# The unmasked attention of a transformer block rewritten: 32-row strips, paired maxima, constant waits, result in SBUF

**Trace summary.** The page is one execution under the profiler, slowest core; times in us unless marked ns, Lnnn a source line. Parts: engine busy times, 40 slices in busy tenths (PEclk is TensorE's granted clock), DMA queues, the critical chain, the costliest instruction groups (busy, mean ns, idle before and its releaser), DMA issues. The chain is left out here.

```text
span 2500.3 us, 44151 instructions
## 1 busy us (share of the span) xinstructions
PE 2251.1 (90%) x13136; PEld 1398.2 (56%) x13136; DVE 1644.8 (66%) x3593; ACT 1248.9 (50%) x2333; POOL 597.7 (24%) x616
## 2 busy tenths in 40 slices
PE   5659999989999975659999999999999879999998
PEld 3235555555555535425555555555555369998997
DVE  3468886877868835768777777777777223444443
ACT  2215554544545540125666566666666635555554
POOL 0006775866767770110000000000000000000000
PEclk8759998999989977758999999999999979999999
DMA  6751131131113004740111101011100120011100
GB/s 184 243 135 43 48 78 45 48 81 45 48 50 77 14 19 174 285 131 5 42 39 35 31 31 35 31 49 34 35 31 10 39 90 22 31 35 35 31 9 14
DMA packets 66698, 153.92 MB, mean 62 GB/s; under 512 B 8508, under 2 KB 26052, under 8 KB 65924
## 3 DMA queue, kind: packets, MB, share of 16 engines
q1 hardware_dynamic: 66440, 150.75, 20.4%
HBM read 87.54 MB, written 62.91 MB: 60 GB/s over the span
## 5 line engine op out<-in xcount | busy, mean ns | idle before, releaser
L893 DVE TENSOR_REDUCE f_part_max<-f_ps_w 128x1 f32<-128x512 f32 x1024 | 633.5, 682 | 165.0 <-PE f_ps_w L693 165.0
L872 ACT ACTIVATE f_probs<-f_ps_s 128x512 f32<-128x512 f32 x1024 | 535.6, 603 | 311.9 <-PE f_ps_s L746 309.1
L872 ACT ACTIVATE a_probs<-a_ps_s 128x512 f32<-128x512 f32 (+3 forms) x768 | 352.7, 491 | 393.2 <-PE a_ps_s L748 247.2
L893 DVE TENSOR_REDUCE a_part_max<-a_ps_w 128x1 f32<-128x512 f32 (+3 forms) x768 | 386.4, 549 | 131.2 <-PE a_ps_w L695 104.3
L693 PE MATMUL f_ps_w<-f_many,f_one 96*128 96x512 f32 x1024 | 425.2, 433 | 26.5 <-DMA f_many<-k2h 26.5
L746 PE MATMUL f_ps_s<-f_one,f_many 100*128 100x512 f32 x1024 | 423.9, 426 | 5.6 <-issue 4.8
L593 POOL TENSOR_TENSOR a_sums<-a_sums,a_probs 128x512 f32<-128x512 f32 (+3 forms) x384 | 375.5, 1009 | 29.7 <-ACT a_probs L872 29.0
L746 PEld LDWEIGHTS f_ps_s<-f_one,f_many 100*128 100x128 f32 x1024 | 191.5, 191 | 251.1 <-ACT f_probs L872 138.4
L746 PE MATMUL a_ps_s<-a_many,a_one 97*128 97x512 f32 (+3 forms) x768 | 312.4, 427 | 17.1 <-issue 11.4
L693 PE MATMUL a_ps_w<-a_one,a_many 96*128 96x512 f32 (+3 forms) x768 | 297.8, 427 | 31.1 <-DMA a_one<-k1h 20.8
L766 PE MATMUL f_ps_o<-f_probs,f_v 128*32 128x512 f32 x2048 | 273.6, 606 | 0.5 <-ACT f_probs L872 0.5
(11 more groups left out here) (184 smaller groups left out, 2264.5 us busy)
## 6 DMA issues: line engine op xcount, KB each, us to landing
a_many<-q1h SPq DMA_DIRECT2D x32, 512.0 KB, 6.7
q1h<-q_hi SPq DMA_DIRECT2D x16, 512.0 KB, 2.7
q1l<-q_lo SPq DMA_DIRECT2D x16, 512.0 KB, 4.0
a_many<-q1l SPq DMA_DIRECT2D x16, 512.0 KB, 8.6
y<-a_y SPq DMA_DIRECT2D x32, 256.0 KB, 2.0
m_y<-y SPq DMA_DIRECT2D x4, 2048.0 KB, 8.0
v<-m_v_ext SPq DMA_DIRECT2D x4, 2048.0 KB, 8.2
f_v<-v SPq DMA_DIRECT2D x16, 512.0 KB, 3.4
```

Of the source, the lines that this page charges most:

```text
L872: nc.scalar.activation(probs[:, k % NP, j, lo:HALF], ps_s[:, (GH * k + j) % NS, lo:HALF], ACT.Exp, scale=scale).then_inc(exp_done, 1)
L893: dve.reduce_max(part_max[:, i, j, kk:kk + 1], ps_w[:, bank, 0:width], AX.X).then_inc(work_free, 1)
```

**Timings so far.**

- Median of 3 runs: 2499.61 us (2499.11 to 2506.88)
- Span of the profiled execution: 2500.3 us (of its own time nothing is recorded but this span)
- PE busy: 2251.1 us (90%)
- DVE busy: 1644.8 us (66%)
- ACT busy: 1248.9 us (50%)
- POOL busy: 597.7 us (24%)
- Unmasked attention, 1250 to 1500 us: PE, DVE, ACT busy: 247.5, 195.9, 157.6 us of 250, granted clock 0.99
- Value products (L766): 2048 instructions: mean 606 ns each, 273.6 us busy in all
- Experts, 2200 to 2500 us: PE, DVE, ACT busy: 286.2, 128.1, 161.9 us of 300, granted clock 0.98

**Task.**

```python
# x: (4, 1024, 128) float32
x = x + layernorm(attn1(layernorm(x)))         # causal, 16 heads of 64, keys and values from a latent of 32
x = x + layernorm(ffn_block(layernorm(x)))
# inside ffn_block (H = 16 heads of HD = 8, no mask):
q = rope(x @ Wq + bq); k = rope(x @ Wk + bk); v = x @ Wv + bv
scores = einsum('bhqd,bhkd->bhqk', q, k) / sqrt(8)
attn = softmax(scores, axis=-1)                # 4 x 16 heads, each 1024 x 1024
ao = einsum('bhqk,bhkd->bhqd', attn, v)
x1 = layernorm(x + ao @ Wo + bo, g1, be1)
gate = softmax(x1 @ Wg + bg), top 2 of 8 experts, renormalised
y = sum_e gate_e * (gelu(x1 @ W1[e] + b1[e]) @ W2[e] + b2[e])
return layernorm(x1 + y, g2, be2)
```

**Modification.** The unmasked attention has its own function, attend_full. The three 8-row parts of a head's queries and keys stand in that head's own 32 partitions (rows 32j to 32j+23, and the negated maximum in row 32j+24), so a product runs over 24 or 25 rows. Max units come in pairs of heads, into two PSUM banks, with one maximum over both. There are two such pairs of banks and three banks for scores (before: three and four single banks). The program is unrolled and waits on constants. The turned maxima are copied by ScalarE and placed by DMA. The result is transposed and divided in that form, without the spread by GpSimd and the second transposition, and stays in SBUF; the experts transpose it (turn_y), copy it, and multiply by an unpadded Wo.

```diff
         attend(nc, "a", True, s["q1h"], s["q1l"], s["k1h"], s["k1l"], s["v1"], s["y1"],
                float(HD1) ** -0.5, t, c)
         prepare_second(nc, t, s, c)
-        attend(nc, "f", False, s["q2h"], s["q2l"], s["k2h"], s["k2l"], s["v2"], s["y2"],
-               float(HD2) ** -0.5, t, c)
+        attend_full(nc, t, s, c)
         experts(nc, t, s, c)
...
+def attend_full(nc, t, s, c):
+    HR = 32
+    KM = 3 * HD2
+    KS = KM + 1
+    STEPS = GROUPS * NC * NT
+    HALVES = GROUPS * NC
+    UPH = 16
+    EARLY = 3
+    LEAD = UPH + 2 * EARLY
+    UNITS = HALVES * UPH
+    NB, NP, NS, NW = 3, 4, 3, 2
+    ORDER = (2, 3, 0, 1)
+    scale = float(HD2) ** -0.5
+    AT_DEN, AT_TURN = 2, NT - EARLY
+    NLOAD = 6
+
+    queue = [("max", u) for u in range(UPH)] + [("turn", 0)] + [("max", u) for u in range(UPH, LEAD)]
+    for n in range(STEPS):
+        queue += [("max", u) for u in (2 * n + LEAD, 2 * n + LEAD + 1) if u < UNITS]
+        if n % NT == AT_DEN and n >= NT:
+            queue.append(("den", n // NT - 1))
+        if n % NT == AT_TURN and n // NT + 1 < HALVES:
+            queue.append(("turn", n // NT + 1))
+    queue.append(("den", HALVES - 1))
+    place = {item: w for w, item in enumerate(queue)}
...
+        q = [sb(f"q{i}", [P, L], F32R) for i in range(NB)]
+        k = [sb(f"k{i}", [P, L], F32R) for i in range(NB)]
+        v = [sb(f"v{i}", [P, NT, GH * R]) for i in range(NB)]
+        rows = sb("rows", [GH, 2, HALF])
+        probs = sb("probs", [P, NP, GH, HALF])
+        raw = sb("raw", [P, 2, HALF])
+        rec = sb("rec", [P, 2, 4, GH])
+        part_max = sb("part_max", [P, 2, 4, GH, NC])
+        neg_max = sb("neg_max", [P, 2, 4, GH])
+        ps_m = ctx.enter_context(nc.psum_tensor("f_ps_m", [P, NW, 2, HALF], F32))
+        ps_s = ctx.enter_context(nc.psum_tensor("f_ps_s", [P, NS, HALF], F32))
+        ps_o = ctx.enter_context(nc.psum_tensor("f_ps_o", [P, HALF], F32))
...
+        @block.sync
+        def _(sp):
+            def load_operands(g):
+                buf = g % NB
+                for dst, parts in ((q[buf], (s["q2h"], s["q2h"], s["q2l"])), (k[buf], (s["k2h"], s["k2l"], s["k2h"]))):
+                    for n, src in enumerate(parts):
+                        for j in range(GH):
+                            sp.dma_start(dst[HR * j + HD2 * n:HR * j + HD2 * (n + 1), :].bitcast(F32),
+                                         src[g, j * HD2:(j + 1) * HD2, :]).then_inc(operands_in[buf], 16)
+
+            def load_v(g):
+                sp.dma_start(v[g % NB][:, :, :], s["v2"][g].rearrange("p t j r -> p t (j r)")).then_inc(v_in[g % NB], 16)
+
+            def place_max(h):
+                g, ch = divmod(h, NC)
+                sp.wait_ge(turn_taken, h + 1)
+                for j in range(GH):
+                    sp.dma_start(q[g % NB][HR * j + KM:HR * j + KS, ch * HALF:(ch + 1) * HALF].bitcast(F32),
+                                 rows[j:j + 1, h % 2, :]).then_inc(max_in, 16)
...
+        @block.tensor
+        def _(pe):
+            def wait_bank(w):
+                if w >= NW:
+                    kind, number = queue[w - NW]
+                    pe.wait_ge(taken[kind], number + 1)
+
+            def max_pair(u):
+                h, i, kk, pair = unit(u)
+                g, ch = divmod(h, NC)
+                buf = g % NB
+                w = place["max", u]
+                if u % (NC * UPH) == 0:
+                    pe.wait_ge(operands_in[buf], 16 * GH * NLOAD * (g // NB + 1))
+                wait_bank(w)
+                at = slice((4 * ch + i) * P, (4 * ch + i + 1) * P)
+                for jj in range(2):
+                    j = 2 * pair + jj
+                    last = pe.matmul(ps_m[:, w % NW, jj, :], q[buf][HR * j:HR * j + KM, at],
+                                     k[buf][HR * j:HR * j + KM, kk * HALF:(kk + 1) * HALF], start=True, stop=True)
+                last.then_inc(max_made, 1)
+
+            def turn_max(h):
+                w = place["turn", h]
+                pe.wait_ge(neg_ready, h + 1)
+                wait_bank(w)
+                for i in range(4):
+                    last = pe.transpose(ps_m[0:GH, w % NW, 0, i * P:(i + 1) * P], neg_max[:, h % 2, i, :],
+                                        c["ident"][:, :])
+                last.then_inc(turn_made, 1)
+
+            def turn_raw(h):
+                w = place["den", h]
+                pe.wait_ge(raw_ready, h + 1)
+                wait_bank(w)
+                for i in range(4):
+                    last = pe.transpose(ps_m[:, w % NW, 0, i * P:(i + 1) * P], raw[:, h % 2, i * P:(i + 1) * P],
+                                        c["ident"][:, :])
+                last.then_inc(den_made, 1)
+
+            def scores(n, pos):
+                g, h, kt = n // (NC * NT), n // NT, n % NT
+                buf, ch, j = g % NB, h % NC, ORDER[pos]
+                m = GH * n + pos
+                if m >= NS:
+                    pe.wait_ge(exp_done, m - NS + 1)
+                pe.matmul(ps_s[:, m % NS, :], k[buf][HR * j:HR * j + KS, kt * P:(kt + 1) * P],
+                          q[buf][HR * j:HR * j + KS, ch * HALF:(ch + 1) * HALF],
+                          start=True, stop=True).then_inc(scores_ready, 1)
+
+            def values(n):
+                g, h, kt = n // (NC * NT), n // NT, n % NT
+                buf = g % NB
+                pe.wait_ge(exp_done, GH * (n + 1))
+                if n % (NC * NT) == 0:
+                    pe.wait_ge(v_in[buf], 16 * (g // NB + 1))
+                if kt == 0 and h > 0:
+                    pe.wait_ge(raw_ready, h)
+                for j in range(GH):
+                    last = pe.matmul(ps_o[R * j:R * j + R, :], v[buf][:, kt, j * R:(j + 1) * R],
+                                     probs[:, n % NP, j, :], start=kt == 0, stop=kt == NT - 1)
+                last.then_inc(pv_done, 1)
+
+            for u in range(UPH):
+                max_pair(u)
+            turn_max(0)
+            for u in range(UPH, LEAD):
+                max_pair(u)
+            for n in range(STEPS):
+                if n % NT == 0:
+                    pe.wait_ge(max_in, 16 * GH * (n // NT + 1))
+                for half in range(2):
+                    u = 2 * n + LEAD + half
+                    if u < UNITS:
+                        max_pair(u)
+                    scores(n, 2 * half)
+                    scores(n, 2 * half + 1)
+                if n % NT == AT_DEN and n >= NT:
+                    turn_raw(n // NT - 1)
+                if n % NT == AT_TURN and n // NT + 1 < HALVES:
+                    turn_max(n // NT + 1)
+                if n > 0:
+                    values(n - 1)
+            values(STEPS - 1)
+            turn_raw(HALVES - 1)
+
+        @block.scalar
+        def _(act):
+            def take_raw(h):
+                act.wait_ge(pv_done, NT * (h + 1))
+                if h >= 2:
+                    act.wait_ge(den_made, h - 1)
+                nc.scalar.copy(raw[:, h % 2, :], ps_o[:, :]).then_inc(raw_ready, 1)
+
+            def take_turned(h):
+                act.wait_ge(turn_made, h + 1)
+                if h >= 2:
+                    act.wait_ge(max_in, 16 * GH * (h - 1))
+                nc.scalar.copy(rows[:, h % 2, :].bitcast(F32R), ps_m[0:GH, place["turn", h] % NW, 0, :]).then_inc(turn_taken, 1)
+
+            take_turned(0)
+            for n in range(STEPS):
+                if n >= NP:
+                    act.wait_ge(pv_done, n - NP + 1)
+                for pos, j in enumerate(ORDER):
+                    m = GH * n + pos
+                    act.wait_ge(scores_ready, m + 1)
+                    nc.scalar.activation(probs[:, n % NP, j, :], ps_s[:, m % NS, :], ACT.Exp,
+                                         scale=scale).then_inc(exp_done, 1)
+                if n % NT == 0 and n > 0:
+                    take_raw(n // NT - 1)
+                if n % NT == AT_TURN and n // NT + 1 < HALVES:
+                    take_turned(n // NT + 1)
+            take_raw(HALVES - 1)
+
+        @block.gpsimd
+        def _(pool):
+            for i in range(NB):
+                pool.memset(k[i][:, :].bitcast(F32), 1.0).then_inc(filled, 1)
+
+        @block.vector
+        def _(dve):
+            def take_max(u):
+                h, i, kk, pair = unit(u)
+                dve.wait_ge(max_made, u + 1)
+                dve.reduce_max(part_max[:, h % 2, i, 2 * pair:2 * pair + 2, kk], ps_m[:, place["max", u] % NW, :, :],
+                               AX.X).then_inc(max_taken, 1)
+                if u % UPH == UPH - 1:
+                    dve.wait_ge(max_taken, u + 1)
+                    if h >= 2:
+                        dve.wait_ge(turn_made, h - 1)
+                    dve.tensor_reduce(neg_max[:, h % 2, :, :], part_max[:, h % 2, :, :, :], AX.X, ALU.max,
+                                      negate=True).then_inc(neg_ready, 1)
+
+            def divide(h):
+                g, ch = divmod(h, NC)
+                b, gg = divmod(g, NG)
```

(139 more changed lines are left out.)

**After the run.** Change in run time: +6.7%.

The kernel became slower: 2671.71 us median of 4 runs (2662.54 to 2672.27) against 2500.82 us of the kernel before; ratio 1.0669, 95% interval 1.0648 to 1.0691.

What follows compares the result with a forecast made beforehand. TensorE, coupled to VectorE, was taken to bound the unmasked attention. Savings of 164 us (steps), 19 us (opening maxima), about 15 us (experts' product) and part of an 11.37 us wait, about 200 us, gave 2300 us, range 2225 to 2405 us.

Steps and rivals of the forecast that it cites:

- TensorE bounds the stage, coupled to VectorE: Unmasked attention before the change: TensorE, working in order and coupled to VectorE, sets the step of 3.34 us.
- then VectorE becomes the limit: Unmasked attention: TensorE work falls from about 3.1 to about 2 us per step, leaving VectorE's maxima, perhaps 2.3 us, as limit.
- Products on different strips overlap: Unmasked attention: consecutive products on different 32-row strips run beside each other, cutting TensorE work to about 2 us per step.
- they do not overlap: Rival for unmasked attention: row strips do not overlap, TensorE keeps about 3.15 us per step; about 2420 us, no separate chance.
- A step of 2.7 us: Unmasked attention: each of 256 steps takes 2.7 us instead of 3.34 us, some coupling remaining.
- this term: Unmasked attention: the shorter step, 0.64 us saved in each of 256 steps, 164 us in all.
- its step of 3.9 us: Unmasked attention if the clock falls to 0.5: value products 2.1 us, others about 1.6 us; kernel about 2580 us.
- the strongest way: Unmasked attention: gaps in TensorE's work lower the clock from 0.99 to 0.5; about 2580 us; chance of slower 0.04.
- the rival: Slower-kernel case in unmasked attention: gaps halve TensorE's clock, step about 3.9 us, kernel about 2580 us; chance of slower 0.04.
- The smaller terms: Outside the step: 19 us from opening maxima, about 15 us from the experts' first product, part of an 11.37 us wait.
- The opening maxima of half a group: Start of unmasked attention: maxima of half a group instead of a whole one go first, saving 19 us.
- Constant waits: Unrolled program waiting on constants: priced at nothing.

**Why the prediction was wrong.**

**The main cause of the measured outcome is TensorE's clock, and it fell because the score and maximum products became narrow: 24 and 25 rows of the array instead of 96 and 100.** In the unmasked attention the granted clock was 0.99 before (2.4 GHz) and 0.56 on average after, mostly 0.50 (1.2 GHz). Three runs show the cause from three sides:

- The change with two blank products (weights of zeros, 128 rows, the result unchanged) added in seven of eight steps took 2362.2 us, at a clock of 0.99 in the stage, against 2671.7 us for the change as it is.
- The change with the strips alone undone, products over 96 and 100 rows again, took 2444.8 us, at a clock of 1.00.
- The kernel before, with its score and maximum products cut to 24 and 25 rows and nothing else changed, took 3032.9 us, at 0.55. It leaves out the low parts, one head in four and the maxima. That it works on other numbers does not explain its clock: the change itself, which leaves nothing out, stood at 0.56, and in the first of these runs products with weights of zeros brought the clock back.

Point by point:

**"TensorE bounds the stage, coupled to VectorE" held; "then VectorE becomes the limit" did not.** With the clock halved TensorE bound it harder: value products, unchanged in code, took 1.94 us instead of 1.06 us a step, and VectorE waited 1.81 us of each 4.16 us. At full clock VectorE worked 2.36 us of a step of 2.71 us and still waited 0.35 us for TensorE, and TensorE waited 0.53 us for ScalarE to free one of the three score banks. So the coupling was there, but it ran through ScalarE too. That a fourth score bank would shorten the step is not shown.

**"Products on different strips overlap" held.** At full clock seven of them ran within 0.76 us, where the eight of a step took 2.15 us before. The rival "they do not overlap", at 2420 us, priced what the change with its strips undone came near, 2444.8 us. The Trainium skill's page "TensorE: Matmul & The Clock Gate" (Part 3) states this overlap, 3.07 times for four row tiles; the trace agrees on the overlap, and no run here measures four tiles by themselves.

**"A step of 2.7 us" held only at full clock.** In the change's own short stretches at full clock a step took 2.71 us. With the blank products the mean was 2.89 us, because two steps in eight hold a transposition and took 3.44 us each where the others took 2.70 to 2.76 us. Counted as the prediction counts, from the end of the opening maxima over 256 steps, that kernel took 2.98 us a step, so even at full clock this term was worth 97 us instead of 164 us. That is the size by which it missed; the kernel as a whole took 2362 us instead of 2300 us, since the experts gained more than expected. Two slips of the prediction's arithmetic change little: its rows give 3.36 us a step before, not 3.34 (5 us in the sum), and its step of 3.9 us with its other terms adds up to about 2610 us, not 2580 us.

**The step that failed is the clock.** The forecast, 2300 us, took 2.7 us a step and let the clock stay at 0.99. It gave 4% to a slower kernel, of which a fall of the clock, at 3.9 us a step and 2580 us, was the strongest way. The clock fell to 0.56; the measured half-clock step was 4.16 us, the mean 4.12 us. So the rival was the right one and its step was near, though 92 us were missing in its total; its chance was far too low. Its mechanism was also wrong. It blamed gaps in TensorE's work. With all four heads' products on one strip, no two of them running beside each other and TensorE busy in 250 of 250 us, the clock was 0.52 and the kernel took 3041.4 us. Gaps were not needed, and the overlap is not what took the clock. The Trainium skill's page "TensorE: Matmul & The Clock Gate" (Part 1) says that the gate is set by how busy the engine has been; by that rule this run would have kept the full clock, and it did not. The measurement decides: busy time alone does not predict the clock.

**The smaller terms held.** The opening maxima of half a group took 18.19 us instead of 38.36 us (19 us were expected). The experts took 480.9 us instead of 507.9 us, 27 us less: 15 us were expected of the product, and part of an 11.37 us wait, which was 6.50 us after. Constant waits, double banks and the turned division brought about 15 us over the steps (3.22 us instead of 3.28 us with wide products). All of this together is worth 61 us, as the form with the strips undone shows (2444.8 against 2505.9 us); the strips add 83 us more where blank products keep the clock (2444.8 to 2362.2 us), and cost 227 us where it is not (2444.8 to 2671.7 us).

**What stays open.** Narrow blank products in place of the wide ones gave 2464.9 us and a mean clock of 0.80, in long stretches at 1.00 and at 0.50. So narrow products do something for the clock, and less than wide ones. How width, number and spacing combine was not measured.

**What to carry to other kernels.**

Before narrowing the products of a kernel that TensorE bounds, look at what else keeps its clock up: here cutting products from about 100 rows to 25 gave nothing per product (one start every 0.24 to 0.25 us at either width) and halved the clock of all that TensorE did, the unchanged products too. Where strips are wanted for their overlap, read the granted clock of the stage first, and try a few wide blank products in places where TensorE waits anyway: two per step turned 2671.7 us into 2362.2 us. A TensorE that is busy all the time may still be at half clock, so busy share and clock have to be read together.

**What the runs showed of the hardware.**

- TensorE without a gap in 250 us, at a granted clock of 0.52, when eight products of each step used 24 or 25 rows; at 1.00 when the same eight used 96 or 100 rows.
- Blank products with weights of zeros brought the clock from 0.56 to 0.99 at 128 rows and to 0.80 at 24 rows. In the wide case zeros did not stop them from counting.
- Products on different 32-row strips overlap: seven, of 512 columns each, within 0.76 us at full clock.
- One maximum over two banks (1024 elements) averaged 1219 ns against 2 x 682 ns; back to back, two took 2.35 us and four single ones 2.48 us, so the gain was 5%.
